# Routed experts: TensorE's loop over tiles written out, expert numbers read eight at a time

### What does this kernel compute?

```python
probs = softmax(einsum('bsd,ed->bse', x, router_w)); token_probs, probs_idx = top_k(probs, 2)
for e in range(8):
    y = gelu(einsum('bsd,fd->bsf', x, wg_w[e]) + wg_b[e])
    h = y * (einsum('bsd,fd->bsf', x, w1_w[e]) + w1_b[e])
    out = einsum('bsf,df->bsd', h, w2_w[e]) + w2_b[e]
    acc = acc + out * gates[e][..., None]
```

### What was edited?

TensorE no longer uses the helper with the loop. Its 43 steps are written out, so all waits are for constants. The expert numbers are read eight at a time at five places, into two sets of eight registers in turn, instead of four at the head of each pass. The order of the pieces within a step, and all other engines, stay as they are.

```diff
+AT_A_TIME = 8
...
-            registers = [ctx.enter_context(pe.register(f"expert_{i}")) for i in range(LEAD + 1)]
-            numbers = []
-
-            def read_experts(h, p):
-
-                if p == 0:
-                    pe.reg_load(registers, g.experts[0:1, ds(2 * h, LEAD + 1)])
-                    numbers[:] = [pe.snap(r, min_val=0, max_val=E0 - 1) for r in registers]
-
-            def read_last_experts(h, p):
-                if isinstance(h, int) and 2 * h + p + 4 >= NT:
-                    read_experts(h + 2, p)
+            registers = [[ctx.enter_context(pe.register(f"expert_{c}_{i}")) for i in range(AT_A_TIME)] for c in range(2)]
+            numbers = {}
+
+            def read_experts(c):
+
+                pe.reg_load(registers[c % 2], g.experts[0:1, LEAD + AT_A_TIME * c:LEAD + AT_A_TIME * c + AT_A_TIME])
+                for i, r in enumerate(registers[c % 2]):
+                    numbers[AT_A_TIME * c + i] = pe.snap(r, min_val=0, max_val=E0 - 1)
...
-                    expert = numbers[3 - p]
+                    expert = numbers[j]
...
-                e = numbers[1 - p]
+                e = numbers[j]
...
-            pipeline(pe, [(0, read_experts), (4, read_last_experts), (1, up(0)), (1, up(1)), (0, turn_x), (1, up(2)), (1, up(3)), (3, down)], NT, 4)
+            for t in range(NT + 3):
+                if (t - 1) % AT_A_TIME == 0 and t <= NT:
+                    read_experts((t - 1) // AT_A_TIME)
+                for lag, work in ((1, up(0)), (1, up(1)), (0, turn_x), (1, up(2)), (1, up(3)), (3, down)):
+                    if 0 <= t - lag < NT:
+                        work((t - lag) // 2, (t - lag) % 2)
```

### What does the profiler show before the change?

One profiled execution on the slowest core, in us unless ns is written; L12 is line 12 of the kernel. 1 busy time (PEld: TensorE's weight loads), 2 busy tenths in 40 slices (PEclk: granted clock), 3 DMA queues, 4 the chain that ended last, 5 costly groups with the idle time before them and its releaser, 6 DMA issues. The chain is left out here.

```text
span 1264.1 us, 33727 instructions
## 1 busy us (share of the span) xinstructions
PE 1018.7 (81%) x8280; PEld 641.3 (51%) x8281; DVE 989.4 (78%) x3267; ACT 751.6 (59%) x1829; POOL 400.8 (32%) x629
## 2 busy tenths in 40 slices
PE   3887777787761489888747776769999999999998
PEld 1555555555541377777635555544444444444443
DVE  3799888888876466666659999988788888888886
ACT  2777666666663365566434444337777777777775
POOL 3456556555533122222277666620000000000000
PEclk9988778778865699999965555559999999999999
DMA  5111111111000222222221111100000000000000
GB/s 156 35 31 40 38 34 32 33 37 37 13 14 15 66 56 64 72 64 67 69 92 47 38 41 42 39 9 1 9 1 8 0 8 8 0 8 5 3 8 9
DMA packets 67797, 42.66 MB, mean 34 GB/s; under 512 B 12897, under 2 KB 65185, under 8 KB 67617
## 3 DMA queue, kind: packets, MB, share of 16 engines
q1 hardware_dynamic: 63648, 33.65, 9.6%
q0 software_dynamic: 4096, 8.40, 2.3%
HBM read 29.40 MB, written 12.62 MB: 33 GB/s over the span
## 5 line engine op out<-in xcount | busy, mean ns | idle before, releaser
L1503 DVE TENSOR_TENSOR hid<-psum,act_out 128x512 f32<-128x512 f32 x256 | 176.9, 691 | 69.3 <-ACT act_out L1466 69.3
L1466 ACT ACTIVATE act_out<-psum 128x512 f32<-128x512 f32 x256 | 152.8, 597 | 109.1 <-PE psum L1415 103.2
L1507 DVE TENSOR_TENSOR hid_lo<-hid,hid_hi 128x512 f16<-128x512 f32 x256 | 174.3, 681 | 5.1 <-ACT hid_hi L1472 5.1
L1472 ACT ACTIVATE hid_hi<-hid 128x512 f16<-128x512 f32 x256 | 159.0, 621 | 0.0
L852 PE MATMUL psum<-x_hi,w 128*128 128x256 f16 x320 | 88.6, 277 | 21.0 <-issue 19.7
L881 POOL TENSOR_TENSOR hid_lo<-hid,hid_hi 128x512 f16<-128x512 f32 x40 | 46.3, 1159 | 167.0 <-ACT hid_hi L910 167.0
L1404 PE MATMUL psum<-CWT,sel 128*128 (+1 forms) x256 | 97.6, 381 | 1.2 <-PEq L976 0.6
L1423 PE MATMUL psum<-hid_hi,W_hi 128*128 128x512 f16 x256 | 97.1, 379 | 0.5 <-DVE hid_lo L1507 0.5
L1413 PE MATMUL psum<-XT_hi,W_hi 128*128 (+1 forms) x256 | 97.5, 381 | 0.0
L1414 PE MATMUL psum<-XT_hi,W_lo 128*128 (+1 forms) x256 | 97.5, 381 | 0.0
L1415 PE MATMUL psum<-XT_lo,W_hi 128*128 (+1 forms) x256 | 97.5, 381 | 0.0
(11 more groups left out here) (244 smaller groups left out, 2637.6 us busy)
## 6 DMA issues: line engine op xcount, KB each, us to landing
xt<-xs SPq DMA_DIRECT2D x40, 128.0 KB, 2.2
ys<-yt SPq DMA_DIRECT2D x40, 128.0 KB, 2.7
w<-in_w_up SPq DMA_DIRECT2D x32, 128.0 KB, 2.1
stage<-in_w SPq DMA_DIRECT2D x32, 128.0 KB, 2.1
b_out<-in_b_down SPq DMA_DIRECT2D x40, 64.0 KB, 2.8
X<-in_x SPq DMA_DIRECT2D x4, 512.0 KB, 7.1
w<-in_w_down SPq DMA_DIRECT2D x32, 64.0 KB, 1.9
out_x<-res SPq DMA_DIRECT2D x8, 256.0 KB, 2.2
```

Source lines behind the costliest of these rows:

```text
L1466: nc.scalar.activation(to, psU[f % 3][0:rows, :], ACT.Silu, scale=1 / (X_SCALE * W_SCALE)).then_inc(silu_ready, 1)
L1472: nc.scalar.activation(hid_hi[:, f % 4, :], hid[:, f % 4, :], ACT.Copy).then_inc(high_ready, 1)
L1503: V.tensor_tensor(hid[:, f % 4, :], psW[f % 2][:, :], act_out[:, f % 2, :], ALU.mult).then_inc(hid_ready, 1)
L1507: V.tensor_tensor(hid_lo[:, f % 4, :], hid[:, f % 4, :], hid_hi[:, f % 4, :], ALU.subtract).then_inc(low_ready, 1)
```

### How fast was the old version?

| | us |
|---|---|
| time, median of 3 (1263.28 to 1267.07) | 1266.52 |
| the profiled execution | 1266.1 |
| its span | 1264.1 |
| TensorE's first and last up-projection group of the stage begin at | 428.1 and 621.0 |
| TensorE busy in 428 to 530 (granted clock 0.97) | 91.42 of 102 |
| TensorE busy in 530 to 630 (granted clock 1.00) | 85.71 of 100 |
| VectorE, ScalarE, GpSimd busy in 530 to 630 | 63.63, 57.67, 23.16 |

### Faster or slower?

New time over old: 1.0082, so slower.

The kernel became slower: 1276.15 us (median of 6, 1274.88 to 1281.31) against 1266.8 us (median of 6, 1263.28 to 1269.08), ratio 1.0082 with a 95% interval of 1.0059 to 1.0106. Forecast were 1258.5 us.

The account below looks back on a forecast made before the run. SyncE, the queue issuing loads and stores, was to bound the routed-expert stage at 9.46 us a pair. 15 pairs give 6 us, two pairs ahead 2 us, the last 0.4: about 8 us, so 1258.5 us, range 1252 to 1266.

Parts of the forecast that it names:

- TensorE's gap of 1.09 us in each of the loop's 18 passes is branch and read.: In the routed-expert stage TensorE idles 18 times, 19.7 us in all, ahead of the first up-projection matmul, for branch and read.
- SyncE sets the pace at 9.46 us a pair of tiles, so that 8 us can be won and not 20.: In 15 pairs of tiles at 9.86 us, SyncE's transfers take over at 9.46, though TensorE without its gap needs 8.77.
- SyncE reaches TensorE through the store and the output tile.: VectorE can't overwrite the output tile before its store has landed, 24.4 us of waiting already; the low part of x stands behind.
- the low part of x: Needed by the next up-projection, it stands behind the output tile in VectorE's order; no size of its own.
- "Five reads of eight numbers stay": 18 branches and most reads go, five reads of eight stay; TensorE alone could win about 17 to 20 us.
- TensorE's own win of 17 to 20: Removing the gaps ahead of the first up-projection matmul could win TensorE alone 17 to 20 us, not all reaching the end.
- SyncE keeps its pace of 9.46 us when TensorE's loop is written out: The sum took 15 pairs from 9.86 to SyncE's 9.46 us, 0.40 each, 6 us, with TensorE written out.
- The prediction's way to a slower kernel: Long straight code reaches TensorE late: a 1.6 us gap at every tile, 38 us more, 1304 us; slower had chance 0.14.

### Why was the prediction wrong?

**The main cause.** The kernel took 1276.2 us instead of 1266.8, as the change traded TensorE's short stops for two costs in a stage whose pace SyncE sets. First, the reads of eight numbers: each of the four inside the stage stops TensorE for 1.9 to 2.1 us, and with only the first read left the written-out kernel took 1268.5 instead of 1276.2 us. Second, the written-out code: with one read, the written-out kernel took 1268.5 us and the loop 1255.3. This code comes in while the stage runs, 17 packets of 16 KB more than with the loop, and SyncE's long issues stand beside these packets; that they are the way by which it costs is shown for a part at most. In a TensorE loop of twelve tiles a pass, whose six packets came in the first pass alone, the pairs of tiles of that pass were 0.33 us longer, by which 17 packets would make some 5 of the 13.2 us (an estimate). The gain was real, for the loop without its reads took 1255.3 us against 1265.3 of the kernel before, measured beside it. In per cent of the kernel before: -0.77 for the reads that go, +1.02 for the code, +0.57 for the reads of eight that come, +0.82 in all.

The shares depend on the order in which one takes the parts. Written out but with four numbers read at each pair, the kernel took what it took before (1265.7 us, ratio 1.0000, 0.9986 to 1.0013), so the whole loss can also be told as that of reading eight at once: a short read in every pair of tiles hides in part in TensorE's waiting, a stop of 2 us every eight tiles does not.

**Step by step.**

- *TensorE's gap of 1.09 us in each of the loop's 18 passes is branch and read.* Right as to what it is, and parted now: with the loop kept and the reads gone 0.26 us were left. It was not waiting for SyncE. But 1.09 is a mean of gaps of about 1.45 and 0.77 us in turn, and they stand ahead of 17 passes and once behind the loop.
- *SyncE sets the pace at 9.46 us a pair of tiles, so that 8 us can be won and not 20.* Right for the loop. Without its reads it ran at 9.54 us a pair, with SyncE waiting for others 1.0 us in 15 pairs, and gained 10 us.
- *SyncE reaches TensorE through the store and the output tile.* Right; but TensorE meets the tile at its down-projection, which can't overwrite the accumulator before VectorE has read it (23.0 us of waiting after the change), ahead of the low part of x (2.1 us), which the prediction named.
- *"Five reads of eight numbers stay"*, with at most some 3 us in TensorE's own win of 17 to 20 and no price in the sum. This step failed. Four of the five cost 8.0 us of stops and, measured at the end, some 7 us (0.57%). By the prediction's own figures TensorE needs 8.77 us a pair and SyncE 9.46, which leaves 0.7 us of room, so that a stop of 2 us takes three pairs to be made good (an estimate). On top, the clock fell to 1.2 GHz for some 3 us behind two of the four.
- *SyncE keeps its pace of 9.46 us when TensorE's loop is written out*, a term that the sum put at nothing. This failed too. The prediction's way to a slower kernel had the code, but reaching TensorE late, at 1304 us. No wait of TensorE for its code shows. Instead, beside the packets of code SyncE's issues took up to 1.72 us where 0.4 is usual, or a store released VectorE after 4.4 us where 2.8 is the median to landing, and a pair took 10.65 us in the mean, reads included, and 10.34 with one read. The price of the written-out code was 13.2 us without reads; with reads of four it was none on balance, where writing out also cut TensorE's own stops from 19.7 to 10.5 us.

The Trainium skill, page "DMA: Bandwidth & Descriptors", section "Queues, rings and completion order", has each DMA engine take turns between its queues a whole packet at a time. By that, a code packet ahead of a part of SyncE's transfer holds it up; the trace agrees as far as long issues (up to 1.72 us) and late stores (up to 4.4 us) stand beside the packets, while no run here shows on which engine they met.

The Trainium skill's page "Runtime: NRT & Kernel Launch", section "Instruction fetch mechanics", gives 16 KiB as the block in which code is loaded, and calls the crossing from block to block mostly hidden. The trace agrees with the size (0.64 MB in 39 packets) and, for TensorE, that it is hidden; for the kernel with one read written-out code was not (1268.5 against 1255.3 us). The same section puts a load of registers at about 200 ns a register; here, in a loop that reads eight instead of four numbers a pass, four registers more made a gap 0.64 us longer in the mean (1.73 against 1.09 us), 0.16 us a register.

**Open.** How much one packet costs: with a TensorE loop of twelve tiles a pass, whose code came in the first pass alone, the pairs of that pass took 0.3 us more than the later ones; in the written-out kernel with one read a pair took 0.8 us more in the mean than with the loop, and there the clock fell as well. Why the written-out kernel with reads of four, with as many packets, is 2.8 us faster than with one. Why a TensorE loop of four tiles a pass took 6.1 us more than one of two (1261.4 against 1255.3 us; 0.4% by the ratios), for two packets more: its pairs took 9.70 us against 9.54 with hardly a packet among them, so something in longer code may cost that isn't its packets. And why the gap of a read is long in every second pass.

### What carries over to other kernels?

Price what a change leaves behind and concentrates, not only what it removes: 18 stops of 1.1 us partly hid, four of 2 us did not. Where another engine's queue of transfers sets the pace, a loop that stays loaded can be worth more than the branch it costs (0.26 us a pass here), as straight code brings its own transfers: without reads the loop was 13.2 us faster, with reads of four the two were even. And when the releaser that the profile names for a wait doesn't explain it, look at the distance between the waits: one every eight tiles pointed at the read that the profile doesn't name, and the wait went with the read.

### What did the runs show of the hardware?

- A loop of TensorE of twelve tiles, six packets or about 98 KB of code, was loaded in its first pass and not again (none in 496 to 622 us).
- TensorE's code came in packets of 16 KB on one queue, GpSimd's in packets of 8 KB on another. Beside TensorE's, SyncE's issues took up to 1.72 us in the changed kernel and up to 1.46 with one read; beside GpSimd's, with 19 more packets on its queue, none was, in the 15 pairs measured, over 0.5 us.
- 64 semaphore additions a tile were enough to make GpSimd, which is busy for 46 us of the stage, the engine that TensorE waits for (21.0 us in 32 waits).
